# Transformer tower with class token: token products and transposition exchange their PSUM banks, rows are added in the attention's order, preparation and end are rearranged

## What was changed

Made tokens go to HT and their transposition to T, which the scores use too. The high part is taken straight from HT before the whole is copied; the transposed tokens are stored with the four positions innermost, which is the attention's order, so the product with `perm` that reordered the attention's rows (OTOK) is dropped for all groups and `ot` is added by token as it lies. Variances are brought into the order of queries and keys by a one-column product with `perm`. In a step, attention stands between parts of the high queries and keys, and all values follow the turned attention. The class row's output takes high and low part as two sets of 64 columns of one weight tile. The last group's second half is made and stored in two quarters, with stores from two queues. In the preparation, units, banks, high and low parts are reordered, and the sums of the key and value weights are taken in pairs.

The core of the diff:

```diff
-UNITS = [... ("w", 4), ("w", 5), ("kv", 3), ("kv", 2), ("kv", 1), ("kv", 0), ...
-BANKS = [0, 1, 2, 0, 1, 2, 0, 1, 2, 0, 2, 1, 3, 3]
+UNITS = [... ("w", 4), ("kv", 3), ("kv", 2), ("w", 5), ("kv", 1), ("kv", 0), ...
+BANKS = [0, 1, 2, 0, 1, 2, 0, 1, 2, 0, 1, 2, 3, 3]
-F1_FIRST, F1_SECOND, V_FIRST, CLS_SPLIT = 2, 16, 14, 12
+F1_FIRST, F1_SECOND, QK_FIRST, VAR_AT, CLS_SPLIT = 6, 16, 6, 4, 8
-        banks = [T, Q, HT, F]
+        banks = [HT, Q, T, F]
...
# ScalarE: tokens
-                    a_.activation(out_, src, ACT.Copy).then_inc(s["whole_done"], 1)
-                    act.wait_ge(s["whole_done"], n)
-                    a_.activation(hh[w][:, :, :], hw[w][:, :, :], ACT.Copy).then_inc(s["hi_done"], 1)
+                    a_.activation(by_head(hh[w]), made, ACT.Copy).then_inc(s["hi_done"], 1)
+                    if later(n, 3):
+                        act.wait_ge(s["lo2_done"], n - 2)
+                    a_.activation(by_batch(hw[w]), made, ACT.Copy).then_inc(s["whole_done"], 1)
...
# ScalarE: setup
+                    high(0)
                     act.wait_ge(args_ready, 1)
                     a_.activation(arg[:, :, :], arg[:, :, :], ACT.Sin, scale=TWO_PI).then_inc(sines_done, 1)
-                    high(0)
+                    seed(3)
                     high(1)
-                    seed(3)
...
# TensorE
                 def queries_keys_lo(n, w):
                     pe.wait_ge(s["lo_done"], n)
-                    run(queries_keys(group(w))[2 * K:]).then_inc(s["qk_done"], 1)
+                    run(queries_keys(group(w))[2 * K:2 * K + VAR_AT])
                     pe.wait_ge(s["vt_ready"], n)
+                    pe.wait_ge(s["mean_ready"], n)
+                    mm(VAR, perm, mv1[:, 1:2], start=True, stop=True, skip_group_check=True).then_inc(s["var_turned"], 1)
+                    run(queries_keys(group(w))[2 * K + VAR_AT:]).then_inc(s["qk_done"], 1)
...
                 def attention_turned(n):
...
-                    mm(OTOK[:, :], perm, ot[:, :], start=True, stop=True).then_inc(s["otok_done"], 1)
...
                 def cls_output(half_):
-                    return passes(Q[:, at], (c2h, c2l, of_token), fh, fl, at)
+                    of = [(k, a) for k in range(K) for a in (fh, fl)]
+                    def columns(n, k, a):
+                        for c in range(0, 512, 256):
+                            m = mm(Q[:, 512 * half_ + c:512 * half_ + c + 256], c2w[:, k, :, :].rearrange("p i n -> p (i n)"),
+                                   a[:, k, at.start + c:at.start + c + 256], start=(n == 0 and c == 0), stop=(n == 2 * K - 1), skip_group_check=True)
+                        return m
...
+                def last_output(n, w):
+                    run(passes(F[:, 512:768], group(w), fh, fl, slice(512, 768))).then_inc(s["f1_done"], 1)
+                    run(passes(T[:, 0:256], group(w), fh, fl, slice(768, L))).then_inc(s["f2_done"], 1)
...
# TensorE: step
                     output_first(i - 1, 1 - u)
                     if attend:
                         scores(i)
-                    run(second_half(1 - u)[F1_FIRST:F1_SECOND])
-                    if load:
-                        h_transposed(i + 1, scored=True)
-                    run(second_half(1 - u)[F1_SECOND:]).then_inc(s["f1_done"], 1)
+                    if attend:
+                        run(second_half(1 - u)[F1_FIRST:F1_SECOND])
                     ...
+                        h_transposed(i + 1)
+                    if attend:
+                        run(second_half(1 - u)[F1_SECOND:]).then_inc(s["f1_done"], 1)
                     if load:
+                        queries_keys_hi(i + 1, 1 - u, 0, QK_FIRST)
                         h_by_token(i + 1, 1 - u)
-                        queries_keys_hi(i + 1, 1 - u)
+                        attention(i)
+                        queries_keys_hi(i + 1, 1 - u, QK_FIRST, 2 * K)
                         ...
                         queries_keys_lo(i + 1, 1 - u)
...
-                    if load:
-                        values_first(i + 1, 1 - u)
...
                     if attend:
                         attention_turned(i)
                     if load:
-                        values_second(1 - u)
+                        values(i + 1, 1 - u)
...
# VectorE: step
                     if load:
                         h_lo(i + 1, 1 - u)
+                    if attend:
+                        attention(i)
                     if load:
                         variance_first(i + 1, htok[1 - u])
+                        variance_turned(i + 1)
+                        queries_keys(i + 1)
+                    if attend:
+                        attended(i, u)
+                    if load:
+                        values(i + 1)
                     if one_of(i, 7, 10):
                         dve.wait_ge(u_ready, 4 if i == 7 else 6)
                     if ahead:
                         powers_first(i + 2)
-                    if load:
-                        queries_keys(i + 1)
-                    if attend:
-                        attention(i)
-                    if attend:
-                        attended(i, u)
-                    if ahead:
                         powers_second(i + 2)
-                    if load:
-                        values(i + 1)
```

More of the change, by code:

```diff
@@ L182, in tower @@
         xr, xi = (xc[:, i, :].rearrange("p (r c) -> p r c", r=R) for i in range(2))
-        cls_y = pm[:, :, :, :].rearrange("p r k c -> p (r k c)")
+        cls_y, cls_lo = (t[0:C, :, :, :].rearrange("p r k c -> p (r k c)") for t in (pm, pt))
         qt = pt[:, :, :, :].rearrange("p r k c -> p (r k c)")[:, 0:R * P].rearrange("p (r a b) -> p r a b", r=R, a=8)
@@ L194, in tower @@
         cls_htok = sb("cls_htok", [P, K, P])
-        c1h, c1l, c2h, c2l = (sb(n, [P, K], F32R) for n in ("c1h", "c1l", "c2h", "c2l"))
+        c1h, c1l = (sb(n, [P, K], F32R) for n in ("c1h", "c1l"))
+        c2p = sb("c2p", [P, K, 2], F32R)
         c2 = sb("c2", [P, K])
@@ L298, in steps, with store_last @@
                 step(i, i % 2)
+        def store_last(eng, at):
+            for cols, name, count in ((slice(0, 512), "y0_done", LAST), (slice(512, 768), "y_ready", LAST), (slice(768, L), "y2_done", 1)):
+                eng.wait_ge(s[name], count)
+                eng.dma_start(out[at, (LAST - 1) * R + 1:, cols], E[R * at.start:R * at.stop, cols]).then_inc(s["y_out"], 16)
         with nc.Block() as block:
@@ L339, in store @@
                     wait("y_ready", n)
-                    for r in range(R):
-                        sp.dma_start(out[:, bass.ds((n - 1) * R + (1 + r), 1), :].rearrange("c o n -> c (o n)"),
-                                     E[C * r:C * r + C, :]).then_inc(s["y_out"], 16)
+                    sp.dma_start(out[:, bass.ds((n - 1) * R + 1, R), :], E[:, :]).then_inc(s["y_out"], 16)
                 def store_cls():
-                    wait("cls_rows", 2)
-                    sp.dma_start(out[:, 0, :], cls_y[0:C, :]).then_inc(s["cls_out"], 16)
+                    wait("cls_rows", 4)
+                    sp.dma_start(out[:, 0, :], cls_y).then_inc(s["cls_out"], 16)
                 def load_wq(k):
@@ L383, in step @@
                         store_cls()
-                    if later(i, 2):
+                    if attend and later(i, 2):
                         store(i - 1)
+                    if not attend:
+                        store_last(sp, slice(0, C // 2))
                     if load:
@@ L417, in setup @@
                     pool.wait_ge(base_ready, 3)
[L418 to L421, removed]
+                    pairs = [t[:, :, :].rearrange("p h z -> p (h z)")[:, 0:L].rearrange("p (k n) -> p k n", k=2) for t in (turns, rest)]
+                    for i, pair in enumerate(pairs):
+                        tt0(pair, wsum[:, 4 * i:4 * i + 2, GD:], wsum[:, 4 * i + 2:4 * i + 4, GD:], ALU.add)
+                    tt0(pairs[0], pairs[0], pairs[1], ALU.add)
+                    g.tensor_tensor(kv_sum[:, :], pairs[0][:, 0, :], pairs[0][:, 1, :], ALU.add).then_inc(kv_summed, 1)
                     pool.wait_ge(wq_summed, 2)
@@ L540, in scale_second, with cls_whole @@
                     g.tensor_tensor(t, t, ffn_bias[:, :], ALU.add).then_inc(s["h2b_ready"], 1)
+                def cls_whole():
+                    pool.wait_ge(s["cls_rows"], 2)
+                    for half_ in range(2):
+                        at = slice(512 * half_, 512 * half_ + 512)
+                        pool.wait_ge(s["cls_moved"], half_ + 1)
+                        g.tensor_tensor(cls_y[:, at], cls_y[:, at], cls_lo[:, at], ALU.add).then_inc(s["cls_rows"], 1)
                 def cls_scale_second():
@@ L559, in start @@
                     powers_second(2)
+                    scale_first(1)
                     cls_queries()
@@ L673, in attended_hi, with cls_low, cls_columns @@
                         a_.activation(hh[w][:, ks, :], hw[w][:, ks, :], ACT.Copy).then_inc(s["hi2_done"], 1)
```

(123 more changed lines are left out.)

117 lines of the change are left out of this document (66 added, 51 removed).

## The computation

```python
h = tok(A_abslog, A_phase, L=1024)          # (32, 64, 1024): 2 Re sum_n Cc[c,h,n] exp(dtA[h,n] t)
h = concatenate([broadcast(cls_tok), h], axis=1)              # (32, 65, 1024)
h = h + attn(layernorm(h))     # per token: 32 heads (8 of keys, values), softmax over a 32x32 score
h = h + ffn(layernorm(h))      # x W^T + bias + sum_e (coeffs*scales)_e (x A_e^T) Bf_e^T
# attn: q, k, v = x Wq + bq, x Wk + bk, x Wv + bv (k, v repeated 4 times)
#       attn = softmax(q k^T / sqrt(32)); out = attn v
```

## Where the time went without the edit

| what | value |
|---|---|
| median of three runs | 535.94 us (535.93 to 536.17) |
| profiled execution's own time | 536.12 us |
| its span | 534.3 us |
| mean granted clock of TensorE | 0.978 |
| TensorE busy | 501.8 us (94%) |
| VectorE busy | 395.7 us (74%) |
| ScalarE busy | 221.4 us (41%) |
| GpSimd busy | 244.4 us (46%) |
| chain that ended last | PE 87%, DVE 6%, ACT 3%, DMA 2% |

### Its profile

The page is one execution under the profiler, slowest core; times in us unless marked ns, Lnnn a source line. Parts: engine busy times, 40 slices in busy tenths (PEclk is TensorE's granted clock), DMA queues, the critical chain, the costliest instruction groups (busy, mean ns, idle before and its releaser), DMA issues.

```text
span 534.3 us, 11404 instructions
## 1 busy us (share of the span) xinstructions
PE 501.8 (94%) x4610; PEld 457.7 (86%) x4610; DVE 395.7 (74%) x513; ACT 221.4 (41%) x296; POOL 244.4 (46%) x203
## 2 busy tenths in 40 slices
PE   2959699979999999999999999999999999999996
PEld 1424259679999999999999999999999999999996
DVE  7896745378887777687888776777777778877663
ACT  5263843434252555252435552434252525261400
POOL 0046635305685727365857273617070807060322
PEclk9979789989999999999999999999999999999998
DMA  8973001110212020212121212121212130303011
GB/s 344 404 288 95 2 10 19 38 21 29 62 31 61 31 60 31 60 31 60 31 60 31 60 31 61 31 61 31 60 31 61 30 74 14 77 3 80 1 42 49
DMA packets 50013, 34.68 MB, mean 65 GB/s; under 512 B 35856, under 2 KB 44176, under 8 KB 49456
## 3 DMA queue, kind: packets, MB, share of 16 engines
q1 hardware_dynamic: 49968, 34.05, 22.6%
HBM read 21.30 MB, written 12.75 MB: 64 GB/s over the span
## 4 chain that ended last, share of the span: by engine, by line
PE 87%; DVE 6%; ACT 3%; DMA 2%; issue 1%; SPq 0%; DVEq 0%; ACTq 0%
PE F L830 33%; PE Q L830 28%; PE T L848 5%; PE T L892 5%; PE HT L857 2%; PE T L967 2%; DMA stage<-in_wt 2%; PE F L928 2%; PE F L967 2%; PE Q L967 1%; PE T L941 1%; PE F L939 1%; PE HT L967 1%; PE F L989 1%; ACT T L690 1%
## 5 line engine op out<-in xcount | busy, mean ns | idle before, releaser
L830 PE MATMUL F<-fh,hh 128*128 128x256 f32 x512 | 105.5, 287 | 0.0
L830 PE MATMUL F<-fl,hh 128*128 128x256 f32 x512 | 102.8, 282 | 0.0
L830 PE MATMUL Q<-wh,hh 128*128 128x256 f32 x384 | 88.9, 297 | 0.0
L527 POOL TENSOR_TENSOR QA<-qkc,cst 128x1024 f32<-128x1024 f32 x16 | 35.8, 2235 | 104.1 <-DMA qkc<-qk_scratch 90.8
L830 PE MATMUL Q<-wl,hh 128*128 128x256 f32 x384 | 83.1, 282 | 0.0
L830 PEld LDWEIGHTS F<-fh,hh 128*128 128x128 f32 x512 | 78.6, 189 | 1.6
L830 PEld LDWEIGHTS F<-fl,hh 128*128 128x128 f32 x512 | 78.8, 189 | 0.0
L673 ACT ACTIVATE hh<-hw 128x512 fp32r<-128x512 f32 x32 | 20.2, 632 | 119.3 <-DVE hw L1242 117.9
L830 PE MATMUL F<-fh,hl 128*128 128x256 f32 x512 | 68.7, 287 | 0.0
L830 PEld LDWEIGHTS F<-fh,hl 128*128 128x128 f32 x512 | 64.1, 189 | 0.7
L830 PEld LDWEIGHTS Q<-wh,hh 128*128 128x128 f32 x384 | 63.4, 189 | 1.3 <-ACT hh L611 0.2
(11 more groups left out here) (236 smaller groups left out, 894.8 us busy)
## 6 DMA issues: line engine op xcount, KB each, us to landing
out_rows<-E SPq DMA_DIRECT2D x64, 128.0 KB, 2.1
stage<-in_wt SPq DMA_DIRECT2D x4, 1024.0 KB, 12.8
ring<-in_wq SPq DMA_DIRECT2D x8, 512.0 KB, 12.2
qk_scratch<-qk SPq DMA_DIRECT2D x16, 256.0 KB, 3.0
qkc<-qk_scratch SPq DMA_DIRECT2D x16, 256.0 KB, 2.6
wsum<-in_wkv SPq DMA_DIRECT2D x1, 2048.0 KB, 20.5
xc<-in_x SPq DMA_DIRECT2D x32, 64.0 KB, 2.3
lora_a<-in_fa SPq DMA_DIRECT2D x1, 1024.0 KB, 6.0
```

What stands on the lines that cost most here:

```text
L527: g.tensor_tensor(QA[:, :, :, :], qkc[:, 0, :, :].unsqueeze(2).to_broadcast([P, B, R, D]), mask_q.unsqueeze(1).unsqueeze(3).to_broadcast([ ...
L830: m = mm(dst[:, at:at + 256], take(t, k), a[:, k, cols.start + at:cols.start + at + 256], start=(n == 0 and at == 0), stop=(n == 3 * K - 1 ...
```

## Measured

Run time stayed within half a per cent, up by 0.35%.

The changed kernel takes 537.25 us, median of seven runs (536.98 to 538.41), beside 535.93 us for the kernel before. The ratio of the runs is 1.0035, 95% interval 1.0019 to 1.0051 (the two medians alone give 1.0025). It is slower by about 0.3%. The forecast was 525 us, with a range of 517 to 533.

What follows compares the result with a forecast made beforehand. TensorE was taken to bound the kernel from the second group on. Savings of 1.5 us in the steps, 3.5 at the end and 6 in the preparation made 11 us off 535.9, so 525 us; range 517 to 533.

Steps and rivals of the forecast that it cites:

- 6 us off the preparation: Before the first tokens: 3 us from earlier high and low parts, 1 from unit order, 2 from products in other waits.
- the 5.5: In the preparation: the shorter of TensorE's two waits for seeds of T, 5.5 us, of which 3 us should go.
- the 2.9: In the preparation: TensorE's 2.9 us of waits for seeds of HT, of which 1 us should go.
- a chain without a break: From the second group on: TensorE's passes alone form the chain of waits, one step lasting 26.2 us.
- the term freed: Each of 14 steps: dropped 0.43 us product less an added 0.2 us variance product frees 0.2 us, 3 us in all.
- half of 3 us: Over the 14 steps: two tighter chains let half of the freed 3 us go, 1.5 us.
- this chain: In each step: statistics seem to arrive within half a microsecond of the variance product, four passes before the low queries end.
- The slack of keys: In a step: 1.4 us between the end of masked queries and keys and the scores, under 1 us expected to remain.
- The end: Last step: fewer class-row products and quartered last rows, less a wait for the turned attention, save 3.5 us.
- The 32 products fewer: Last step's class row: 64 instead of 96 products take away 3.7 us, since 48 took 5.60 us.
- The wait for the turned attention: Last step: this wait gives back about 1 us of what the class row's fewer products save.
- The strongest way to be slower: Statistics or keys over a microsecond late in all 14 steps: net 1.2 us each, 17 us, against 9.5 saved; about 543 us.

## Review

### Why the prediction was wrong

- **Main cause: the opening, 7.45 us longer.** The forecast took 6 us off the preparation: "The earlier high and low parts should take 3 us of the 5.5 and the new order of the units 1 us of the 2.9", and 2 us for products put into other waits. For the first two groups its sum had no term, since it took TensorE's passes as a chain without a break from the second group on. This is the step that failed: it credited the waits that the change aims at, and did not follow the new dependencies through the preparation and the first two groups. The first output pass starts at 127.37 instead of 119.92 us, 2.1 us of it lost before the first tokens and 5.3 us behind them. With the preparation's order put back, and VectorE's calls and the value passes of the first two groups put into another order, the kernel took 531.74 us instead of 537.25, 0.8% less than the kernel before. How these 5.5 us divide between the two edits is less sure: the second alone gave 2.9 us, the first alone nothing in the median.
- **In the preparation** the wait that the change aims at did shrink, from 5.5 to 4.0 us, not by 3. But VectorE stood 2.59 us for the transfer of the first query weights, which the new order puts ahead of the means; and the last seed of F, now issued after ScalarE's high parts, kept TensorE 2.4 instead of 0.6 us. The other seeds' waits, of which the new order of units was to take 1 us, went from 4.5 to 4.9 us. All waits of TensorE there rose from 10.9 to 13.0 us.
- **In the first two groups**, TensorE's waits rose from 5.9 to 9.6 us, and four of them are new. It waits 2.3 us for the class row's queries and keys: its transposition of the first group's tokens moved behind the class row's passes, so the statistics that VectorE takes ahead of them begin at 84.10 instead of 79.11 us. It waits 1.35 us for a low part, 3.1 us for the mean that the new variance product needs, and 0.8 us for the variance that values now wait for. The wait for the mean has a chain behind it: the scores and the transposed tokens share T now, so the first scores must be read before the second group's tokens can be turned, yet VectorE still put ahead of those scores a low part that came only after ScalarE's copies. With VectorE's order there changed and part of the values put behind the turned attention, the waits were 7.4 us and the kernel took 534.31 us. That edit gained more than waits. TensorE's granted clock then stayed at 1.00, where the changed kernel's fell to 0.73 and 0.84 between 116 and 124 us, after 8 us in which TensorE was busy for 4.6; and the same products kept it busy 40.6 instead of 42.9 us. The kernel before, at 42.2 us, has such a fall too, so the fall hardly counts among what the change lost.
- **The steady step: the term freed was right, who gets it was wrong.** The forecast freed 0.2 us of TensorE a step and let half of 3 us go. TensorE did become 4.0 us less busy over 14 steps, but the steps fell by 0.3 us in all: the limit moved to VectorE, whose chain now holds the variance's trip over TensorE and is as long as the old step. With 0.7 us of VectorE's statistics left out of each step, the steps fell by 3.1 us. The forecast named this chain, and expected the statistics within half a microsecond of the variance product; TensorE did wait at most 0.5 us for them, 2.2 us over the steps. What it left out is the length of VectorE's whole turn. Over the 14 steps VectorE is busy 20.3 us more, and 13.9 of them lie in one sum that takes 2.80 instead of 1.22 us where it meets GpSimd's masking, in 13 steps now and in 4 before. No run moves that sum alone. The slack of keys, which was to fall from 1.4 to under 1 us, is gone in that step and averages 0.8 us, where it averaged 1.0 before.
- **The end: right in kind, too small.** Forecast 3.5 us, measured 5.4: with the end put back the kernel took 542.64 us instead of 537.25. The 32 products fewer are worth 3.7 us at 5.60 us for 48, as forecast. The wait for the turned attention that was to give back 1 us is 0.2 us, and the tail behind TensorE's last product is 3.4 instead of 5.1 us, a gain of 1.7 us where 0.8 was forecast.
- **The strongest way to be slower** put the loss into every step. The loss came once, in the opening.

### What to carry to other kernels

Where the steady part has no slack to give back, time in the opening is handed on to the end: in the traces of the changed kernel and of three kernels with a reordered opening, the first output pass lay between 120.7 and 127.4 us, and the 14 steps behind it took 371.5 to 372.4 us each time. So a new dependency must be followed through the first passes, where there is no earlier work to hide it. When work is taken from the limiting engine, add up the in-order list of the next one for a whole step, its waits on others included: here TensorE became 4.0 us less busy over 14 steps, VectorE's turn was as long as the old step, and 0.3 us of gain was left. A product that goes over another engine and back belongs where later passes hide the trip; moved to the end of those passes it made the kernel 5.2 us slower.

### What the runs showed of the hardware

ScalarE's copy of a 128x1024 tile out of PSUM took twice as long once it stored the four positions innermost, so that elements written one after another lie four floats apart. Before, then after:

```profile
99.85 1.02 ACT L609 ACTIVATE hw<-T 128x1024 f32<-128x1024 f32 x1
```

```profile
105.05 2.05 ACT L637 ACTIVATE hw<-HT 128x1024 f32<-128x1024 f32 x1
```

In the changed kernel the high part is copied from the same tile just before, with runs of 32 floats written one after another, and takes half as long:

```profile
104.13 1.02 ACT L634 ACTIVATE hh<-HT 128x1024 fp32r<-128x1024 f32 x1 [0.16 <-PE HT L893]
```

The Trainium skill, "Advanced Engine Details and Errata", section "SBUF Cachelines", speaks of lines of 16 bytes and of a penalty when each access falls into another line; this trace agrees, with 1.02 against 2.05 us, though no run here changes the stride alone.

VectorE's sum of two tiles (128x1024) took 2.81 us in the turn shown above, at 451.32 us, and 1.22 us at its shortest. It began while GpSimd masked the queries, and ended 1.1 us after that:

```profile
450.86 2.18 POOL L546 TENSOR_TENSOR QA<-qkc,cst 128x1024 f32<-128x1024 f32 x1 [7.27 <-DMA qkc<-qk_scratch]
```

In the changed kernel its mean is 2.51 us, before 1.68 us, since its new place in VectorE's order meets GpSimd's masking in 13 of the 14 steps, before in 4; over 16 groups that is 13 us of VectorE's added time. The Trainium skill, "SBUF — State Buffer", section "SBUF: two separate sides", states that a VectorE operation with two inputs in SBUF and a GpSimd operation that reads SBUF need the same pair of ports, and that the one that starts first holds it for its whole instruction while the other is blocked. The trace agrees, with 1.22 and 2.81 us.
